# Order inside a step of the attention loop: side pieces ahead of the value products, and normalising at the step's end

## The diff under test

In a step with value products TensorE now issues scores, pieces, value products, row sums; before, it issued scores, value products, row sums, pieces. VectorE likewise reads the step's pieces ahead of normalising the tile that the step finishes. The pieces, the products and the waits before each are the same; only their order within a step differs, and steps that finish no batch are as before on both engines.

```diff
@@ TensorE, loop over the steps @@
                 g, u = divmod(s, NU)
+                for kind, pg, i in pieces:
+                    piece(kind, pg, i)
                 if 0 <= s < NALL:
                     for v in BATCH_AT.get(u, ()):
                         value_product(g, v)
                     if u in LAST and LAST.index(u) in ADDED_TILES:
                         added_sums(g, LAST.index(u))
-                for kind, pg, i in pieces:
-                    piece(kind, pg, i)
@@ VectorE, loop over the steps @@
                 if 0 <= s < NALL:
                     if u in ADDS and adds_on_vector(g):
                         add_up(g, u)
-                    if u in LAST:
-                        normalise(g, LAST.index(u))
                 if s - (NG - 1) * NU - Y_STEP - 2 in LAST:
                     normalise2(LAST.index(s - (NG - 1) * NU - Y_STEP - 2))
                 for n, (kind, pg, i) in enumerate(pieces):
                     if kind not in TAKEN_BY_ACT:
                         piece(kind, pg, i)
+                if 0 <= s < NALL and u in LAST:
+                    normalise(g, LAST.index(u))
```

## The program it belongs to

```python
q = (rmsnorm(h @ w_q_a) @ w_q_b)        # 20 heads, 192 plain + 64 rotary columns
k = [rmsnorm(h @ w_kv_a[:64]) @ w_kv_b, rope(k_rope)]   # rotary key is shared by all heads
scores = q @ k.T * 256 ** -0.5          # causal
attn = softmax(scores)
out = (attn @ v) @ w_o                  # v: 32 columns a head
x = x + ga * out
h = layernorm(x) * (1 + cb) + sb
x = x + gb * (fp8(h) @ fp8(W).T + bias)
```

## Where the time went without the edit

| what | value |
| --- | --- |
| time, median of 3 runs | 435.17 us (434.71 to 437.06) |
| the profiled execution | 435.0 us, span 433.2 us |
| PE busy | 380.4 us (88% of the span) |
| DVE busy | 320.0 us (74%) |
| ACT busy | 253.7 us (59%) |
| POOL busy | 175.3 us (40%) |
| chain that ended last | PE 65%, DVE 15%, POOL 8%, issue 5%, ACT 5% |

### One profiled run, no edit

How to read it: one execution, slowest core, us unless ns; L and a number is a source line. 1 busy time by engine, 2 the same in 40 slices (tenths; PEclk the granted TensorE clock), 3 DMA queues, 4 the chain that set the end, 5 groups by cost and what they waited for, 6 DMA issues and landing times.

```text
span 433.2 us, 9549 instructions
## 1 busy us (share of the span) xinstructions
PE 380.4 (88%) x3474; PEld 283.7 (65%) x3474; DVE 320.0 (74%) x792; ACT 253.7 (59%) x558; POOL 175.3 (40%) x154
## 2 busy tenths in 40 slices
PE   3976998999998999889899889899899999989713
PEld 3865776767776776667677566677666677767501
DVE  4576787788789787564887664788665889976677
ACT  1344533546465489786379787478787256668150
POOL 2256126022050559985158556148557021111202
PEclk9996999999999999999999999999999999999955
DMA  8970000004335006224104424103424400000002
GB/s 279 298 263 0 2 0 2 2 12 111 75 72 125 2 2 145 54 54 117 26 2 102 96 48 117 33 2 92 104 50 107 140 2 0 2 2 2 0 0 98
DMA packets 18016, 28.57 MB, mean 66 GB/s; under 512 B 3761, under 2 KB 7442, under 8 KB 17970
## 3 DMA queue, kind: packets, MB, share of 16 engines
q1 hardware_dynamic: 17538, 27.37, 24.1%
q10 hardware_dynamic: 432, 0.59, 0.4%
HBM read 10.12 MB, written 1.05 MB: 26 GB/s over the span
## 4 chain that ended last, share of the span: by engine, by line
PE 65%; DVE 15%; POOL 8%; issue 5%; ACT 5%; DMA 1%; POOLq 0%; DVEq 0%; ACTq 0%
PE ps L1134 9%; PE ps L1000 9%; PE ps L1101 8%; PE ps L1106 7%; PE ps L1103 7%; PE ps L1011 4%; PE ps L1144 4%; PE ps L1109 3%; POOL added L618 3%; DVE rec L1463 2%; PE ps L957 2%; POOL q_full L591 2%; PE ps L1111 2%; ACT probs L822 2%; DVE row_part L1388 2%
## 5 line engine op out<-in xcount | busy, mean ns | idle before, releaser
L822 ACT ACTIVATE probs<-ps 128x512 f32<-128x512 f32 x180 | 106.7, 593 | 126.3 <-PE ps L1109 63.3
L1000 PE MATMUL ps<-k_hi,q_hi 128*128 128x512 f32 (+2 forms) x240 | 81.9, 393 | 7.0 <-DVE row_part L1388 4.2
L1385 DVE CUSTOM_DVE_ANT_0 ps<-ps,mask 128x128 f32<-128x128 f32 (+3 forms) x160 | 77.4, 499 | 10.2 <-PE ps L1000 9.0
L1101 PE MATMUL ps<-q_hi,k_hi 128*128 128x512 f32 x180 | 75.0, 416 | 0.7 <-ACT ps L814 0.7
L1106 PE MATMUL ps<-q_hi,k_lo 128*128 128x512 f32 x180 | 71.1, 395 | 0.0
L1103 PE MATMUL ps<-q_lo,k_hi 128*128 128x512 f32 x180 | 71.0, 394 | 0.0
L1463 DVE RECIPROCAL rec<-ps 128x128 f32<-128x128 f32 x40 | 38.3, 956 | 39.4 <-PE ps L1144 39.2
L814 ACT ACTIVATE ps<-shift 128x512 f32<-128x512 f32 x104 | 61.0, 597 | 2.7
L1388 DVE TENSOR_REDUCE row_part<-ps 128x1 f32<-128x512 f32 x80 | 54.8, 685 | 7.7 <-PE ps L1000 7.3
L1000 PEld LDWEIGHTS ps<-k_hi,q_hi 128*128 128x128 f32 x240 | 43.1, 191 | 25.5 <-issue 11.2
L618 POOL TENSOR_TENSOR added<-added,probs 128x512 f32<-128x512 f32 x42 | 54.0, 1285 | 12.6 <-ACT probs L822 7.9
(11 more groups left out here) (183 smaller groups left out, 599.7 us busy)
## 6 DMA issues: line engine op xcount, KB each, us to landing
q_hi<-swapped SPq DMA_DIRECT2D x32, 128.0 KB, 2.4
q_lo<-swapped SPq DMA_DIRECT2D x32, 128.0 KB, 2.4
q_hi<-q_full SPq DMA_DIRECT2D x64, 64.0 KB, 2.0
q_lo<-q_full SPq DMA_DIRECT2D x64, 64.0 KB, 2.0
wqT<-in_wqT_dram SPq DMA_DIRECT2D x5, 288.0 KB, 10.9
x<-in_x_dram SPq DMA_DIRECT2D x2, 512.0 KB, 5.1
x<-in_x_dram SPq DMA_DIRECT2D x1, 1024.0 KB, 6.2
out_dram<-oT SPq DMA_DIRECT2D x4, 256.0 KB, 2.3
```

What stands on the lines that cost most here:

```text
L822: nc.scalar.activation(probs[:, n % NP_, :], score_bank(u), ACT.Exp, scale=SCALE).then_inc(exp_done, 1)
L1000: return nc.tensor.matmul(b[:, 0:wide], q_hi[g % 2][:, j, qt * P:(qt + 1) * P], k_hi[:, k0:k0 + wide], start=True, stop=True)
L1101: nc.tensor.matmul(b, k_hi[:, keys], hi[:, :, part], start=not seeded(g, qt), stop=False, skip_group_check=seeded(g, qt))
L1385: last = V.tensor_tensor_reduce(b[:, 0:w], b[:, 0:w], mask[:, CH - w:], 1.0, LOWEST, ALU.add, ALU.max, accum_out=dst)
```

## Forecast, written ahead of the run

The prediction took the loop to be bound by TensorE's own work, so only its stalls could move. Its terms, 2.5 + 2 + 1 - 2.5 = 3 us off 435.2, gave 432.2, put at 432.5 us, range 428.5 to 437.5.

## Timing with the edit

Faster: a run takes 1.1% less time than it did.

| | before | changed |
| --- | --- | --- |
| time, median of 4 runs | 435.0 us (434.71 to 437.06) | 429.95 us (429.4 to 433.37) |
| ratio | | 0.9887, 95% interval 0.985 to 0.9924 |
| span of the profiled execution | 433.2 us | 428.1 us |

The account below looks back on a forecast made before the run.

Parts of the forecast that it names:

- The row sums: TensorE's 5.2 us wait for GpSimd's added rows: pieces issued ahead of the row sums fill part, perhaps 2 us saved.
- The side banks: TensorE's 5.5 us of stalls at banks VectorE has not read: pieces read first save half, about 2.5 us.
- the outer groups: First and last group: VectorE no longer idles for row sums with pieces unread, perhaps another 1 us saved.
- The shift broadcast: Step 5 of four seeded groups: issued ahead of the products, it waits for its shift, 0.6 us each, about 2.5 us lost.
- The rival: VectorE's crowded first steps: one more 1.1 us TensorE stall in each of five groups, about 438 us; chance of slower 0.19.

## Afterwards

### Why the prediction was right in direction and low in size

The forecast was 432.5 us with faster as the likeliest outcome; measured were 429.95 us, inside the range, with nearly twice the gain that was forecast (5.05 against 2.7 us). A step below is one pass of the loop on TensorE, 36 for each of the five groups of heads (0 to 4), and a step's side pieces are the products whose results another engine reads at once, in four PSUM buffers (side banks) used in turn. Lengths of steps are read from the starts of the score products; the loop, from the first of these to the last, took 359.9 us before and 352.7 changed.

**The main cause: GpSimd's query rotation got its operand earlier.** Issuing the side pieces ahead of the value products mattered most in step 24 of groups 1 to 3. There a batch of four value products had stood ahead of the last rotary query product. GpSimd takes its instructions in order, and its rotation of that product (2.66 us) was queued ahead of the last addition of row sums that TensorE needs in step 27. Before, the rotation of group 2 ran at 252.25 us of the span, the addition at 254.98, and the row sums stalled until 256.31; now they run at 249.69, 252.42 and 253.86, with no stall (1.4 us of the difference is a lead from earlier steps, 1.2 us comes from step 24). Step 27 fell from 3.56 us to 2.54, 2.37 and 2.36, which is 3.4 of the 4.6 us by which groups 1 to 3 got shorter. With the order changed in step 24 alone the kernel took 432.87 us against 436.41. With both orders left as they were and only GpSimd's rotation moved behind its additions it took 432.75 against 436.41, with step 27 at 2.30 us. So this part is shown, by TensorE's side and by GpSimd's. It is the largest single part and about half of the whole: with every step changed except step 24 the profiled loop took 356.1 us, which is 3.5 us for step 24 and 3.7 for all other steps. The timed runs of that kernel, 432.02 us against 436.41 (428.6 to 433.5), are too spread to show the 3.5 us: their ratio of 0.989 is that of the changed kernel.

The Trainium skill, on the page PSUM — Partial Sum Buffer, section "Engine vs sequencer instructions", says that ScalarE, VectorE and GpSimd queues are strict FIFO. The trace agrees: the addition's operand had left ScalarE by 250.1 us, GpSimd was idle for 2.36 us ahead of the rotation, and the addition still ran only behind it.

**The row sums, forecast at 2 us: right wait, wrong mechanism.** The forecast counted on pieces in the same step filling part of the 5.2 us wait for GpSimd. With all steps changed except step 24, that filling can be read by itself: step 27 went from 3.56 to 3.46 us, 0.1 us a group. (The list of waits has 4.0 us for it against 5.2, which overstates the gain: the addition still ended 8.3 us after the start of step 24, and the one piece, where it stood behind the row sums, had moved the next score product by 0.1 us only.) The whole wait went, from 5.2 to 1.0 us, because the engine waited for was served three steps earlier. The forecast followed the wait one step back, to GpSimd's addition, and not on to what stood ahead of that addition in GpSimd's queue. That the total stayed inside the range owes something to luck: the 3.4 us from this unforeseen cause were partly hidden by a start that came 2.1 us later.

**The side banks, forecast at 2.5 us and 1 us for the outer groups: right in kind and in sum, not in its split.** VectorE now reads the row maxima before it normalises. Step 1 of groups 1 to 3 fell by 1.1 to 1.3 us and step 2 rose by 0.7, so about half was given back, as forecast. Steps 0 to 2 together got 1.6 us shorter in groups 1 to 3 and 2.2 us in groups 0 and 4, 3.8 us in all against 3.5 forecast. VectorE's order alone, with TensorE's as before, gave 434.74 us against 436.78, with the same 1.6 us in steps 0 to 2 of groups 1 to 3; in the loop of groups 0 and 4 together it gave only 0.3 us, where the whole change gave 2.6. Which waits of those two groups went is not shown.

**The shift broadcast, forecast to cost 0.6 us in each of four groups: right in kind and size, but for three groups.** Step 5 of groups 1 to 3 grew by 0.78 us, since the broadcast of a shift, a product that spreads ScalarE's result for the scores of a tile, now stands at that result with the value products behind it. Step 6 shrank by 0.45. With that step's order put back on TensorE, steps 5 and 6 together took 0.65 us less in each of these groups, 2.0 us in all, and the kernel took 428.88 us against 436.78. Against the kernel before, the two steps grew by only 1.0 us in these groups together, because VectorE's order by itself had shortened step 6 by 0.32 us in each. Group 4 paid nothing: its step 5 grew by 0.1 us and step 6 shrank by as much.

**The rival, TensorE standing at a side bank with value products behind it: it occurs, but small with VectorE's new order.** It is what happens when TensorE's order is changed and VectorE still normalises first in groups 1 to 4: 439.97 us against 436.41, where the stretch of groups 1 to 3 has 7.1 us of waits at the wide maxima (5.5 before) and 6.6 us at the shift broadcasts (0.6 before). With VectorE's new order these are 1.8 and 2.5 us. TensorE's half needs VectorE's; VectorE's alone gave 2.0 us.

**What the forecast did not have.** Ahead of the first score, where the instructions are the same, the changed kernel's profiled execution was 2.1 us later (45.0 against 42.9 us). In that pair the loop gained 7.2 us and the span 5.1. Why the start differed is not settled; the last section has what the traces show.

### What to carry to other kernels

When an engine waits for a slow helper, read what the helper did just before: if it was idle at the head of its queue with a ready instruction behind, it can be fed earlier or the two can be swapped, and the latter here gave 3.7 us without touching the busy engines. When the producer's order within a step is changed, see whether the consumer that empties the buffers has to be changed alike: here the gain of 5.05 us turned into a loss of 3.6 without it. Length by step, from the starts of one recurring instruction, separates gains that the total and the list of waits mix.

### What the runs showed of the hardware

The time ahead of the loop differs between these kernels, though their instructions there are the same. The first score product came at 42.9, 43.3 and 43.1 us in three traces (before, step 24 alone, GpSimd's rotation moved) and at 44.8 to 45.0 us in the five others. The five late ones are all those in which VectorE has its new order in group 0, the three early ones those in which it has the old one, whatever TensorE's order is. That order first matters behind the first score product, and there is one trace of each kernel, so chance and cause can't be told apart here. If it was no chance, the 2.1 us are a price of the change.

Parts of the kernel before and then of the changed one. The first three lines have the us of the stretch, then busy us and instructions of PE, PEld, DVE, ACT and POOL, then the granted clock, the DMA share and GB/s; the others are matmuls, with start and us:

```profile
15.00:20.00 5.00, 5.00 (x33) 4.85 (x32) 1.23 (x5) 2.11 (x10) 0.00 (x0) 1.00 1.05 339
...
25.00:30.00 5.00, 5.00 (x25) 4.20 (x24) 3.60 (x6) 3.46 (x21) 1.39 (x1) 1.00 0.84 337
...
35.00:40.00 5.00, 4.47 (x16) 3.94 (x16) 2.36 (x8) 2.67 (x6) 4.67 (x4) 0.50 0.00 0
...
15.04 3.89 PE L912 MATMUL ps<-wa,hT 128*128 128x224 f32 x16
...
24.70 1.68 PE L912 MATMUL ps<-wa,hT 128*128 128x224 f32 x8
```

```profile
15.00:20.00 5.00, 5.00 (x21) 4.64 (x20) 0.31 (x1) 2.11 (x10) 0.00 (x0) 1.00 1.05 321
...
25.00:30.00 5.00, 5.00 (x21) 4.57 (x21) 2.07 (x5) 3.09 (x18) 0.47 (x1) 0.66 0.98 392
...
35.00:40.00 5.00, 1.81 (x8) 1.58 (x9) 4.39 (x11) 1.66 (x4) 4.60 (x5) 0.91 0.00 0
...
15.05 4.94 PE L912 MATMUL ps<-wa,hT 128*128 128x224 f32 x16
...
26.07 3.04 PE L912 MATMUL ps<-wa,hT 128*128 128x224 f32 x8
```

In the late ones TensorE first does fewer matmuls at a granted clock of 1.00 (18 to 26 in 15 to 20 us, against 29 to 33). In the changed kernel sixteen matmuls take 4.94 us instead of 3.89. Then the clock falls to 0.50, its 1.2 GHz level, at different times. In all five late traces it is 0.50 in 26 to 28 us, under matmuls without a gap, so that eight of them take 3.04 us instead of 1.68, and low once more in 40 to 42 us. In the early ones it stays at 1.00 up to 32 us and is 0.50 in 36 to 40 us, behind a stretch in which TensorE had stood idle (in the kernel before, for 3.01 us ahead of 34.97). What slowed the first matmuls stays open.
